# A linear-attention layer with experts on eight cores: the key state of three head groups as one batch, with its operands exchanged

## The chip, the cores and the metric

The kernel runs on the 8 cores of one Trainium2 chip. Each core computes 128 of the 1024 rows of the output, with no exchange between cores. The metric is the device time in microseconds of the slowest core.

## What is computed

The reference is one layer: `x + attention(layernorm(x))`, then `x + experts(layernorm(x))`, for x of 1024 x 256. Cut to what matters here:

```python
# H = 16 heads, DK = DV = 128, M = 64 slots
q, k = rope(hs @ Wq.T), rope(hs @ Wk.T); v = hs @ Wv.T
s = clip(hs @ Ws1.T @ Ws2.T + bs2, -32, 32)          # per head, T x M
z = cumlogsumexp(s, axis=time); es = exp(s); enz = exp(-z)
A  = tril(q @ k.T) * scale
ok = enz * (A @ es)                                   # T x M
qv = softmax(ok)
o  = tril((qv * enz) @ es.T) @ v
out = (rmsnorm(o) * g_norm * silu(hs @ Wg.T)) @ Wo.T
```

For the rows of one core, `A @ es` splits into the core's own 128 rows and all rows before them. The rows before enter as a state, for each head `S = sum over t of k[t]^T es[t]`, 128 x 64. This key state is what the change touches. The values enter in the same manner, but by the feature state `E = sum of h[t]^T es[t]` of the normalised rows, to which Wv is applied once for each group. All inputs are float32. The second half is a mixture of 7 experts and one shared expert.

## The kernel before

A core holds its own chunk of 128 rows as slot 0 and the chunks before it as slots 1 to 7 (chunks that lie behind it are zero and their exponentials are switched off). The 16 heads go in 4 groups of 4 heads (`NG`, `G`), and the work is 32 steps: step `n = 8 g + s` is slot s of group g (`STEPS`, `NC` = 8).

In each step TensorE projects the keys of slot n (`keys`, L477, three terms of a split into fp32r high and low parts, 128 x 512) into one of two banks; VectorE rotates them by two products (L773, L776 in `rotate_keys`) into two tiles rk, and GpSimd adds the two (L1290 in `add_keys`) into `k[n % 2]`, or into `k_own` for slot 0. TensorE also makes the slot logits (`slot_logits`, L491) of the next slot; VectorE clips them (L788), and ScalarE takes the exponentials twice, into an fp32r tile es2 (L1075) and a float32 tile es (L1076). GpSimd makes the low part of es (L1299) and adds es to a running sum (L1307).

One step later `add_state(n - 1)` adds slot n - 1 to the states. L502 is the key state: for each of the four heads the keys (128 x 128) are the loaded weights and the head's exponentials (64 columns) move; each float32 matmul is two records in a trace, so eight per slot. It accumulates over the seven slots in `S_bank`. L512 is the feature state, six fp32r matmuls of 256 columns. In the next group's first step `take_S` on VectorE scales the bank into S (L803), and `take_E` on ScalarE copies the features.

Between these lie the stages of attention, by two hand-written tables: `MIDDLE` has a step's stages before the logits, `END` those after the states, each with a number of groups that it is back (1: the group before). `FIRST_MIDDLE` and `FIRST_END` are those of group 0, and `TAIL` what is left at the end. Each engine goes through the same tables in its own queue, in order. The stages named below are: `cum`, the cumulative sum of the exponentials (L582, L585) and its reciprocal; `q`, `k_turn`, `a`, the own block's queries, turned keys and products; `ok open` and `ok` (L591, L597), own block and state part of ok; `p`, `w2`, `o open`, `o`, the softmax's way to the output; `og_back` and `wo`, the output projection, whose four sums VectorE adds to x (L878); `v` and `gate`, projections of the own rows (L563, in group 0 L558); `values_sum` (L573), the feature state times Wv, with weights of 64 columns (a head's feature state), 128 moving columns (Wv), and heads at partitions 0 and 64 of the bank in turn. Stages use three banks in turn.

The weights of v and gate are split for fp32r through one tile vg2: ScalarE copies the high part (`projection_hi`, L1061) at the end of steps 2 and 4 of a group, VectorE the low part (`projection_lo`, L782) at the end of steps 3 and 5, by the table `SPLITS`. For gate, `projection_hi` waits on `v_full`, the end of v's matmuls. The next group's key weights are split likewise; GpSimd makes half of the low part at the end of step 6 (L1276).

In the opening the rows arrive in five lots; `rows2` turns the third lot on TensorE (L441), after which ScalarE and VectorE split it, and keys of step 2 read it. `keep_busy` (L636) issues matmuls of ones. SyncE issues all loads. After the attention the experts run (L679, L704).

## Time and profile before

| | |
|---|---|
| median of 3 runs | 210.89 us (210.61 to 211.13) |
| profiled execution, own time | 211.69 us |
| its span on the slowest core (core 1) | 209.8 us |
| spans of the 8 cores | 205.5 to 209.8 us |
| mean granted clock | 0.992 on cores 1 and 7, 0.999 to 1.000 on the others |
| TensorE matmul busy | 197.8 us (94%) |
| VectorE, GpSimd, ScalarE busy | 140.4, 113.0, 84.2 us |
| key state L502, 224 records | 28.5 us busy |
| feature state L512, 168 records | 26.9 us busy |
| keys L477, 186 records | 50.4 us busy |

The span runs from the first to the last instruction of a core; the execution's own time has 1.9 us more around it. The busy share is the share of the span in which an engine has an instruction under way. Matmuls overlap, so that the mean duration of one is longer than its share of the busy time; the distance between two starts says what one costs in a row.

### The profile page before, as it was taken

What the parts mean: (1) busy time and instruction counts of PE and PEld (TensorE: products, weight loads), DVE (VectorE), ACT (ScalarE), POOL (GpSimd) and SP (SyncE); (2) the same over time, 40 slices, a digit from 0 to 9 for tenths busy, and PEclk for the clock granted to TensorE, in tenths of its full rate; (3) what the DMA queues carried; (4) which work ended last, traced back from release to release, by engine and by line L of the source; (5) the groups of instructions that cost most, each with busy time, mean ns of one, the idle gap of its engine ahead of it and who ended that gap; (6) DMA issues with size and microseconds to landing.
All of it is one profiled execution on the core that took longest, in us unless ns stands there. A gap on an engine that the chain in (4) does not pass through costs nothing.

```text
span 209.8 us, 3752 instructions; the slowest of 8 cores (205.5 to 209.8 us)
## 1 busy us (share of the span) xinstructions
PE 197.8 (94%) x1343; PEld 174.4 (83%) x1343; DVE 140.4 (67%) x265; ACT 84.2 (40%) x210; POOL 113.0 (54%) x141
## 2 busy tenths in 40 slices
PE   7939899889999999999999999999999899999994
PEld 7724797778988989898899989889988777999982
DVE  1681877658977759697886768888648766542344
ACT  2443974334207363321527540334362143038430
POOL 3490797599267777824687792368779202100000
PEclk9997999999999999999999999999999999999999
DMA  5999306200148000321900023000000019900000
GB/s 115 282 274 342 123 3 251 100 5 27 75 123 330 0 3 0 123 77 58 389 8 3 0 97 106 0 2 0 3 2 0 3 45 312 371 27 0 3 0 25
DMA packets 6498, 19.44 MB, mean 93 GB/s; under 512 B 648, under 2 KB 2416, under 8 KB 6480
## 3 DMA queue, kind: packets, MB, share of 16 engines
q1 hardware_dynamic: 6480, 19.20, 27.1%
q8 instruction: 11, 0.18, 0.3%
q14 instruction: 7, 0.06, 0.1%
HBM read 19.07 MB, written 0.13 MB: 92 GB/s over the span
## 4 chain that ended last, share of the span: by engine, by line
PE 72%; DVE 9%; DMA 5%; issue 5%; POOL 4%; ACT 3%; SPq 2%; POOLq 0%; DVEq 0%; ACTq 0%
PE bank L477 14%; PE bank L502 9%; PE bank L512 8%; PE bank L679 7%; DMA wv<-wv_in 5%; PE bank L534 3%; PE bank L563 3%; PE bank L704 3%; PE bank L558 2%; PE bank L630 2%; PE bank L491 2%; PE bank L619 2%; PE bank L525 2%; PE bank L606 2%; PE bank L597 2%
## 5 line engine op out<-in xcount | busy, mean ns | idle before, releaser
L477 PE MATMUL bank<-wk,hT 128*128 128x512 f32 x186 | 50.4, 405 | 0.2 <-ACT hT L1035 0.2
L1290 POOL TENSOR_TENSOR k<-rk,rk 128x512 f32<-128x512 f32 x28 | 37.1, 1323 | 7.9 <-DVE rk L776 7.9
L477 PEld LDWEIGHTS bank<-wk,hT 128*128 128x128 f32 x186 | 33.0, 188 | 8.1 <-issue 1.2
L773 DVE TENSOR_TENSOR rk<-bank,turns_s 128x512 f32<-128x512 f32 x32 | 22.0, 687 | 22.0 <-PE bank L477 21.9
L502 PE MATMUL bank<-es,k 128*128 128x64 f32 x224 | 28.5, 270 | 0.8 <-POOL k L1290 0.8
L502 PEld LDWEIGHTS bank<-es,k 128*128 128x128 f32 x224 | 27.4, 192 | 1.7 <-issue 0.8
L1075 ACT ACTIVATE es<-sclip,first_s 128x256 fp32r<-128x256 f32 x28 | 14.3, 511 | 34.9 <-DVE sclip L788 21.0
L1299 POOL TENSOR_TENSOR es<-es,es 128x256 fp32r<-128x256 f32 x28 | 22.7, 811 | 10.1 <-ACT es L1076 10.0
L512 PE MATMUL bank<-es,h 128*128 128x256 f32 x168 | 26.9, 295 | 0.0
L512 PEld LDWEIGHTS bank<-es,h 128*128 128x128 f32 x168 | 21.8, 190 | 0.0
L776 DVE TENSOR_TENSOR rk<-bank,turns_s 128x512 f32<-128x512 f32 x32 | 21.7, 679 | 0.0
L1307 POOL TENSOR_TENSOR acc<-acc,es 128x256 f32<-128x256 f32 x24 | 17.6, 733 | 0.0
L1076 ACT ACTIVATE es<-sclip,first_s 128x256 f32<-128x256 f32 x28 | 13.9, 498 | 0.0
L788 DVE TENSOR_SCALAR sclip<-bank 128x256 f32<-128x256 f32 x32 | 13.3, 414 | 0.6 <-PE bank L491 0.5
L491 PE MATMUL bank<-w,s 96*128 96x256 f32 x32 | 10.9, 341 | 1.7 <-DVE sclip L788 1.0
L636 PE MATMUL bank<-ones 128*128 128x128 f32 x76 | 11.4, 311 | 1.1 <-POOL neghalf L1332 1.1
L636 PEld LDWEIGHTS bank<-ones 128*128 128x128 f32 x76 | 10.9, 225 | 1.1 <-POOL neghalf L1332 1.1
L1314 POOL TENSOR_TENSOR qT<-rq 128x512 f32<-128x512 f32 x4 | 5.1, 1277 | 12.0 <-DVE rq L823 12.0
L1290 POOL TENSOR_TENSOR k_own<-rk,rk 128x512 f32<-128x512 f32 x4 | 5.3, 1336 | 8.7 <-DVE rk L776 8.7
L563 PE MATMUL bank<-vg,hT 128*128 128x512 f32 x36 | 9.4, 396 | 0.0
L491 PEld LDWEIGHTS bank<-w,s 96*128 96x128 f32 x32 | 6.1, 189 | 4.0 <-DVE sclip L788 1.4
L878 DVE SCALAR_TENSOR_TENSOR xs<-bank,rstd,xs 128x256 f32<-128x256 f32 x16 | 7.7, 483 | 1.7 <-PE bank L630 1.0
(175 smaller groups left out, 361.0 us busy)
## 6 DMA issues: line engine op xcount, KB each, us to landing
wm_b<-wmoe SPq DMA_DIRECT2D x5, 768.0 KB, 10.4
wm_a<-wmoe SPq DMA_DIRECT2D x3, 768.0 KB, 7.1
wk_raw<-wk_in SPq DMA_DIRECT2D x4, 512.0 KB, 5.0
wv<-wv_in SPq DMA_DIRECT2D x4, 512.0 KB, 7.9
wq<-wq_in SPq DMA_DIRECT2D x4, 512.0 KB, 7.0
wg<-wg_in SPq DMA_DIRECT2D x4, 512.0 KB, 3.6
wo<-wo_in SPq DMA_DIRECT2D x4, 512.0 KB, 6.2
xs<-x_in SPq DMA_DIRECT2D x3, 256.0 KB, 6.8
```

The lines of the kernel that those rows point to most:

```text
L477: last = pe.matmul(k_bank[n % 2][:], hT[:, a, kt, s * P:(s + 1) * P], wk[g % 2][:, b, kt, :], start=(a + b + kt == 0), stop=(b == 1 and kt ...
L491: pe.matmul(sl_bank[:, 0:GM], s96[:, s * P:(s + 1) * P], w96[:, g * GM:(g + 1) * GM], start=True, stop=True).then_inc(sl_full, 1)
L502: last = pe.matmul(S_bank[:, h * M:(h + 1) * M], k[n % 2][:, h * DH:(h + 1) * DH], es[n % 2][:, h * M:(h + 1) * M], start=(s == 1 and h == ...
L512: last = pe.matmul(E_bank[:, kt * GM:(kt + 1) * GM], h2[:, a, s - 1, kt * P:(kt + 1) * P], es2[n % 2][:, b], start=(s == 1 and kt + a + b ...
L563: last = pe.matmul(bk[:], hT[:, a, kt, 0:P], vg2[:, b, kt, :], start=(a + b + kt == 0), stop=(b == 1 and kt == KT - 1))
L636: pe.matmul(dst[:, 0:P], ones[:], ones[:], start=True, stop=True)
L679: last = pe.matmul(dst[:, (i * KT + mt) * P:(i * KT + mt + 1) * P], matrix(2 * j + i, w)[:, kt, mt * P:(mt + 1) * P], rhs(i, kt), start=(k ...
L773: dve.tensor_tensor(rk[n % 2][0][:].rearrange("p (h s d) -> p h s d", h=G, s=2), src, cs, ALU.mult)
L776: dve.tensor_tensor(rk[n % 2][1][:].rearrange("p (h s d) -> p h s d", h=G, s=2), src[:, :, ::-1, :], sn, ALU.mult).then_inc(k_read, 1)
L1290: pool.tensor_tensor(dst[:], rk[n % 2][0][:], rk[n % 2][1][:], ALU.add).then_inc(k_ready, 1)
L1299: pool.tensor_tensor(es2[n % 2][:, 1], es[n % 2][:], es2[n % 2][:, 0].bitcast(F32), ALU.subtract).then_inc(es_lo, 1)
L1307: pool.tensor_tensor(acc[g % 2][:], acc[g % 2][:], es[n % 2][:], ALU.add).then_inc(acc_ready, 1)
```

## The change

1. **Key state in groups 0 to 2.** The seven slots are no longer added one by one. A new stage `S_sum` runs in the first step of the next group, before `values_sum`: for each of seven slots and four heads the exponentials (128 x 64) are the loaded weights and the keys (128 columns) move, two heads on partitions 0 to 63 and two on 64 to 127. That gives the state turned. VectorE scales it into `St`, a stage `S_turn` turns it by two transposes one step later, and ScalarE copies it to S. Group 3 keeps the old form (`add_keys_state`), at the same place.
2. **Keys and exponentials are kept**: eight tiles k and eight tiles es instead of two. The first product of the rotation goes straight to k, and GpSimd adds the second in place; k_own becomes k[0].
3. **A third bank for keys** in groups 0 to 2: the bank that S took.
4. **The tables.** `cum`, `ok`, `w2`, `o`, `og_back`, `q`, `k_turn`, `p`, `a`, `es_turn`, and `v` move one step later; `gate` and `wo` stay. `SPLITS` is unchanged. In the opening, `rows2` moves ahead of `v`.
5. Tiles are placed differently, some over each other, to make room.

```diff
-        MIDDLE = ((("cum", 1),), (("ok open", 1), ("ok", 1)), (), (("w2", 1), ("o open", 1)),
-                  (("o", 1),), (("og_back", 1),), (), (("wo", 1), ("wo more", 1)))
+        MIDDLE = ((), (("cum", 1), ("S_turn", 1)), (("ok open", 1), ("ok", 1)), (), (("w2", 1), ("o open", 1)),
+                  (("o", 1),), (("og_back", 1),), (("wo", 1), ("wo more", 1)))
-        END = ((("q", 0), ("values_sum", 1)), (("k_turn", 0),), (("p", 1), ("a", 0)), (("es_turn", 0),), (("v", 0),), (),
-               (("gate", 0),), ())
+        END = ((("S_sum", 1), ("values_sum", 1)), (("q", 0),), (("k_turn", 0),), (("p", 1), ("a", 0)), (("es_turn", 0),),
+               (("v", 0),), (("gate", 0),), ())
...
-        FIRST_MIDDLE = ((), (("feat0", 0), ("v", 0), ("rows2", 0)), (("rows3", 0), ("feat1", 0)), (("rows4", 0), ("feat2", 0)),
+        FIRST_MIDDLE = ((), (("feat0", 0), ("rows2", 0), ("v", 0)), (("rows3", 0), ("feat1", 0)), (("rows4", 0), ("feat2", 0)),
...
+        LAST_THREE = NC * HERE
+        def k_bank(n):
+            return k_banks[n % 3] if n < LAST_THREE else k_banks[n % 2]
+        def last_in_bank(n):
+            return n - 3 if n < LAST_THREE + 2 else n - 2
...
-                if n >= 2:
-                    pe.wait_ge(k_read, n - 1)
+                if last_in_bank(n) >= 0:
+                    pe.wait_ge(k_read, last_in_bank(n) + 1)
...
             def add_state(n):
                 g, s = divmod(n, NC)
+                if g == HERE:
+                    add_keys_state(n)
                 if s == 1 and g > 0:
-                    pe.wait_ge(S_ready, g)
                     pe.wait_ge(E_ready, g)
                 pe.wait_ge(es_ready, n + 1)
-                pe.wait_ge(k_ready, n + 1)
-                for h in range(G):
-                    last = pe.matmul(S_bank[:, h * M:(h + 1) * M], k[n % 2][:, h * DH:(h + 1) * DH],
-                                     es[n % 2][:, h * M:(h + 1) * M],
...
+                elif name == "S_sum":
+                    pe.wait_ge(es_ready, (g + 1) * NC)
+                    pe.wait_ge(k_ready, (g + 1) * NC)
+                    for s in range(1, NC):
+                        for h in range(G):
+                            at_m = M * (h % 2)
+                            last = pe.matmul(bk[at_m:at_m + M, h // 2 * DH:(h // 2 + 1) * DH],
+                                             es_tile(g * NC + s)[:, h * M:(h + 1) * M], k[s][:, h * DH:(h + 1) * DH],
+                                             start=(s == 1 and h < 2), stop=(s == PRE and h >= 2), skip_group_check=True)
+                    last.then_inc(S_done, 1)
+                elif name == "S_turn":
+                    pe.wait_ge(St_ready, g + 1)
+                    turn(bk, St, NPAIR).then_inc(S_turned, 1)
...
             def rotate_keys(n):
...
+                if n >= NC:
+                    dve.wait_ge(*((kt_full, n // NC) if s == 0 else (S_done, n // NC)))
...
-                dve.tensor_tensor(rk[n % 2][0][:].rearrange("p (h s d) -> p h s d", h=G, s=2), src, cs, ALU.mult)
+                dve.tensor_tensor(k[s][:].rearrange("p (h s d) -> p h s d", h=G, s=2), src, cs, ALU.mult)
...
-                pool.tensor_tensor(dst[:], rk[n % 2][0][:], rk[n % 2][1][:], ALU.add).then_inc(k_ready, 1)
+                pool.tensor_tensor(k[s][:], k[s][:], rk[n % 2][:], ALU.add).then_inc(k_ready, 1)
```

How the instructions stand on TensorE around the first step of group 1 (bank, k, es and the like are the tiles; L numbers are each kernel's own). Before, L502 is the key state, L512 the feature state, L534 q, L573 values_sum:

```order
L512 MATMUL bank<-es_0,h 128x256 x6
L477 MATMUL bank<-wk,hT 128x512 x6
L582 MATMUL bank<-es_own,msk_r 128x256 x2
L585 MATMUL bank<-acc,ones_r 128x256 x2
L491 MATMUL bank<-w,s 128x256
L502 MATMUL bank<-es,k 128x64 x4
L512 MATMUL bank<-es_1,h 128x256 x6
L534 MATMUL bank<-hTo,wq 128x128 x8
L573 MATMUL bank<-wv,ET 64x128 x8
L477 MATMUL bank<-wk,hT 128x512 x6
```

And now, where L573 is `S_sum`, L539 the feature state, L613 values_sum, L622 and L625 `cum`, and L552 `S_turn`:

```order
L496 MATMUL bank<-wk,hT 128x512 x6
L510 MATMUL bank<-w,s 128x256
L539 MATMUL bank<-es_1,h 128x256 x6
L573 MATMUL bank<-k,es 64x128 x28
L613 MATMUL bank<-wv,ET 64x128 x8
L496 MATMUL bank<-wk,hT 128x512 x6
L622 MATMUL bank<-es_own,msk_r 128x256 x2
L625 MATMUL bank<-acc,ones_r 128x256 x2
L552 MATMUL bank<-first_s,St 128x128 x2
L510 MATMUL bank<-w,s 128x256
L561 MATMUL bank<-hTo,wq 128x128 x8
L496 MATMUL bank<-wk,hT 128x512 x6
```

The slots have lost their four matmuls, 28 stand together ahead of the value sum, and `cum` follows the next keys.

TensorE from `v` to `gate` in group 1, before (both are L563, L477 keys, L525 og_back):

```order
L563 MATMUL bank<-vg,hT 128x512 x6
L477 MATMUL bank<-wk,hT 128x512 x6
L525 MATMUL bank<-first_s,og 128x128 x4
L491 MATMUL bank<-w,s 128x256
L502 MATMUL bank<-es,k 128x64 x4
L512 MATMUL bank<-es_0,h 128x256 x6
L477 MATMUL bank<-wk,hT 128x512 x6
L491 MATMUL bank<-w,s 128x256
L502 MATMUL bank<-es,k 128x64 x4
L512 MATMUL bank<-es_1,h 128x256 x6
L563 MATMUL bank<-vg,hT 128x512 x6
```

And now (L659 is `o`, L603 v and gate, L552 og_back):

```order
L552 MATMUL bank<-first_s,es_own 128x128 x2
L496 MATMUL bank<-wk,hT 128x512 x6
L659 MATMUL bank<-v,w2T 128x128 x4
L510 MATMUL bank<-w,s 128x256
L539 MATMUL bank<-es_0,h 128x256 x6
L603 MATMUL bank<-vg,hT 128x512 x6
L496 MATMUL bank<-wk,hT 128x512 x6
L552 MATMUL bank<-first_s,og 128x128 x4
L510 MATMUL bank<-w,s 128x256
L539 MATMUL bank<-es_1,h 128x256 x6
L603 MATMUL bank<-vg,hT 128x512 x6
```

Two projections of keys, two logits and two feature states stood between v and gate; now there is one of each.

ScalarE at the same place, before (L1147 the squares of o, L1075 and L1076 the exponentials, L1112 v's copy, L1061 the high part of gate's weights, L1155 og_back):

```order
L1147 ACTIVATE w2T,ssq<-bank 128x128 [waits og_ready]
L1147 ACTIVATE w2T,ssq<-bank 128x128 x3
L1075 ACTIVATE es_1<-sclip,first_s 128x256 [waits acc_ready,state_done,clip_ready]
L1076 ACTIVATE es<-sclip,first_s 128x256
L1112 ACTIVATE v<-bank 128x512 [waits o_full,v_full]
L1061 ACTIVATE vg<-wg 128x1024 [waits v_full,wg_here]
L1155 ACTIVATE ogT_first<-bank,gn_half 128x512 [waits og_t_full,half_ready]
L1075 ACTIVATE es_0<-sclip,first_s 128x256 [waits acc_ready,state_done,clip_ready]
```

And now (L1172 the copy of es_turn, L1103 the high part, L1197 the squares, L1116 and L1121 the exponentials):

```order
L1172 ACTIVATE esT<-bank 128x256 [waits w2_full,es_t_full]
L1103 ACTIVATE vg<-wg 128x1024 [waits v_full,wg_here]
L1197 ACTIVATE w2T,ssq<-bank 128x128 [waits og_ready]
L1197 ACTIVATE w2T,ssq<-bank 128x128 x3
L1116 ACTIVATE es_0<-sclip,first_s 128x256 [waits state_done,clip_ready]
L1121 ACTIVATE es<-sclip,first_s 128x256 [waits acc_ready,S_done]
L1162 ACTIVATE v<-bank 128x512 [waits o_full,v_full]
L1205 ACTIVATE ogT_first<-bank,gn_half 128x512 [waits og_t_full,half_ready]
```

The high part of gate's weights, which waits on `v_full`, stood behind the squares and the exponentials; now it stands ahead of them.

## Rows read from the trace of the kernel before

**Rows 1.** Busy time by stretch, core 1: us, PE, PEld, DVE, ACT, POOL, PEclk, DMA

```profile
57.80:96.10 38.30, 38.26 (x268) 34.72 (x266) 29.34 (x49) 15.58 (x37) 25.18 (x28) 1.00 0.25 90
...
134.40:171.00 36.60, 35.44 (x251) 31.56 (x248) 26.27 (x42) 13.14 (x34) 23.18 (x26) 1.00 0.00 1
```

**Rows 2.** Timeline, core 1, TensorE: start us, us busy, engine, line, what

```profile
69.52 1.00 PE L502 MATMUL bank<-es,k 128*128 128x64 f32 x8
...
70.33 0.96 PE L512 MATMUL bank<-es,h 128*128 128x256 f32 x6
...
65.15 0.38 PE L525 MATMUL bank<-first_s,pnz 128*128 128x128 f32 x2
```

**Rows 3.** Timeline, weight loads of values_sum in step 16 and of the keys behind it

```profile
95.05 0.90 PEld L573 LDWEIGHTS bank<-wv,ET 128*64 128x64 f32 x16
...
96.13 1.22 PEld L477 LDWEIGHTS bank<-wk,hT 128*128 128x128 f32 x6 [0.17 <-issue]
```

**Rows 4.** The opening: one stretch, and timeline of v and of keys of step 2

```profile
15.00:20.00 5.00, 4.40 (x13) 2.38 (x13) 0.30 (x1) 0.88 (x2) 1.19 (x1) 0.66 0.99 331
...
15.60 3.49 PE L558 MATMUL bank<-wv,hTo 128*128 128x512 f32 x4 [3.32 <-DMA wv<-wv_in]
...
20.26 1.93 PE L477 MATMUL bank<-wk,hT 128*128 128x512 f32 x6 [0.17 <-ACT hT L1035]
```

**Rows 5.** Timeline from keys of step 6 to cum in group 0

```profile
42.55 1.65 PE L477 MATMUL bank<-wk,hT 128*128 128x512 f32 x6
...
44.86 1.08 PE L502 MATMUL bank<-es,k 128*128 128x64 f32 x8 [0.54 <-POOL k L1290]
...
49.76 1.30 POOL L1276 TENSOR_TENSOR wk<-wk_raw,wk 128x512 fp32r<-128x512 f32 x1
...
50.54 1.55 PE L477 MATMUL bank<-wk,hT 128*128 128x512 f32 x6
...
52.81 0.51 PE L585 MATMUL bank<-acc,ones_r 128*128 128x256 f32 x2 [0.48 <-DVE acc L797]
```

**Rows 6.** Timeline of group 1, steps 3 to 8

```profile
70.06 1.51 DVE L782 TENSOR_TENSOR vg<-wv,vg 128x1024 fp32r<-128x1024 f32 x1
...
76.75 1.53 PE L477 MATMUL bank<-wk,hT 128*128 128x512 f32 x6
...
77.44 1.05 ACT L1061 ACTIVATE vg<-wg 128x1024 fp32r<-128x1024 f32 x1
...
80.27 1.55 PE L477 MATMUL bank<-wk,hT 128*128 128x512 f32 x6
...
81.98 0.68 DVE L773 TENSOR_TENSOR rk<-bank,turns_s 128x512 f32<-128x512 f32 x1
...
83.39 1.55 PE L563 MATMUL bank<-vg,hT 128*128 128x512 f32 x6
...
84.97 0.60 ACT L1117 ACTIVATE sg<-bank 128x512 f32<-128x512 f32 x1 [0.42 <-PE bank L563]
...
89.59 0.41 DVE L788 TENSOR_SCALAR sclip<-bank 128x256 f32<-128x256 f32 x1
...
90.97 0.40 PE L582 MATMUL bank<-es_own,msk_r 128*128 128x256 f32 x2
```

**Rows 7.** Timeline of group 3, steps 28 to 31

```profile
151.48 0.28 ACT L1147 ACTIVATE w2T<-bank 128x128 f32<-128x128 f32 x1 [2.30 <-DVE og L869]
...
152.70 0.20 POOL L1324 TENSOR_TENSOR den<-ssq,epssum 128x4 f32<-128x4 f32 x1 [0.49 <-ACT w2T L1147]
...
153.37 1.52 PE L477 MATMUL bank<-wk,hT 128*128 128x512 f32 x6
...
156.29 1.29 POOL L1290 TENSOR_TENSOR k<-rk,rk 128x512 f32<-128x512 f32 x1 [0.89 <-DVE rk L776]
...
157.96 1.00 PE L502 MATMUL bank<-es,k 128*128 128x64 f32 x8
...
161.38 1.07 PE L502 MATMUL bank<-es,k 128*128 128x64 f32 x8 [0.26 <-POOL k L1290]
```

More of the change, by code:

```diff
@@ L116, in build @@
         hTo = sb(ctx, "hTo", [P, KT, P])
-        ws1_s = sb(ctx, "ws1_s", [P, 2, KT, P], F32R)
-        w96_raw = sb(ctx, "w96_in", [96, H * M])
+        opening = ExitStack()
+        ws1_s = sb(opening, "ws1_s", [P, 2, KT, P], F32R)
+        w96_raw = sb(opening, "w96_in", [96, H * M])
+        opening.close()
+        V = sb(ctx, "V", [P, NPAIR * DH])
+        pnz = sb(ctx, "pnz", [P, GM])
+        enz = sb(ctx, "enz", [P, GM])
+        okz = sb(ctx, "okz", [P, GM])
+        okd = sb(ctx, "okd", [P, GM])
+        pexp = sb(ctx, "pexp", [P, GM])
         w96 = sb(ctx, "w96", [96, H * M], F32R)
@@ L138, in build @@
         wo = [sb(ctx, f"wo{i}", [P, G, D]) for i in range(2)]
-        rk = [[sb(ctx, f"rk{i}_{j}", [P, GW]) for j in range(2)] for i in range(2)]
-        k = [sb(ctx, f"k{i}", [P, GW]) for i in range(2)]
-        k_own = sb(ctx, "k_own", [P, GW])
+        ffn = ExitStack()
+        hn2 = sb(ffn, "hn2", [P, D])
+        h2T = sb(ffn, "h2T", [P, KT, P])
+        prT = sb(ffn, "prT", [NE, P])
+        ffn.close()
+        rk = [sb(ctx, f"rk{i}", [P, GW]) for i in range(2)]
+        k = [sb(ctx, f"k{i}", [P, GW]) for i in range(NC)]
         sclip = [sb(ctx, f"sclip{i}", [P, GM]) for i in range(2)]
-        es = [sb(ctx, f"es{i}", [P, GM]) for i in range(2)]
+        es = [sb(ctx, f"es{i}", [P, GM]) for i in range(NC)]
         es2 = [sb(ctx, f"es2_{i}", [P, 2, GM], F32R) for i in range(2)]
@@ L284, in build @@
         run = [x for n in range(STEPS) for x in at(MIDDLE, n) + at(END, n)] + list(TAIL)
-        read_out = {"cum": (enz_ready, 1), "values_sum": (V_ready, 1), "ok open": (okz_ready, 1), "p": (pT_ready, 2),
+        read_out = {"cum": (enz_ready, 1), "values_sum": (V_ready, 1), "S_sum": (St_ready, 1), "S_turn": (S_ready, 1), "ok open": (okz_ready, 1), "p": (pT_ready, 2),
                     "w2": (w2T_ready, 1), "o open": (ssq_ready, 1), "og_back": (ogT_ready, 1), "wo": (wo_added, 4, 2),
@@ L459, in keys @@
                     for kt in range(KT):
-                        last = pe.matmul(k_bank[0][:], hTo[:, kt, :], wk_raw[:, kt, :], start=(kt == 0), stop=(kt == KT - 1))
+                        last = pe.matmul(k_bank(0)[:], hTo[:, kt, :], wk_raw[:, kt, :], start=(kt == 0), stop=(kt == KT - 1))
                     last.then_inc(k_full, 1)
@@ L476, in keys @@
                     for kt in range(KT):
-                        last = pe.matmul(k_bank[n % 2][:], hT[:, a, kt, s * P:(s + 1) * P], wk[g % 2][:, b, kt, :],
+                        last = pe.matmul(k_bank(n)[:], hT[:, a, kt, s * P:(s + 1) * P], wk[g % 2][:, b, kt, :],
                                          start=(a + b + kt == 0), stop=(b == 1 and kt == KT - 1))
@@ L492, in slot_logits, with add_keys_state @@
                           w96[:, g * GM:(g + 1) * GM], start=True, stop=True).then_inc(sl_full, 1)
-            def add_state(n):
-                g, s = divmod(n, NC)
-                if s == 1 and g > 0:
-                    pe.wait_ge(S_ready, g)
-                    pe.wait_ge(E_ready, g)
+            def add_keys_state(n):
+                s = n % NC
+                if s == 1:
+                    pe.wait_ge(k_read, LAST_THREE)
                 pe.wait_ge(es_ready, n + 1)
@@ L501, in add_state @@
                 for h in range(G):
-                    last = pe.matmul(S_bank[:, h * M:(h + 1) * M], k[n % 2][:, h * DH:(h + 1) * DH],
-                                     es[n % 2][:, h * M:(h + 1) * M],
+                    last = pe.matmul(S_bank[:, h * M:(h + 1) * M], k[s][:, h * DH:(h + 1) * DH],
+                                     es_tile(n)[:, h * M:(h + 1) * M],
                                      start=(s == 1 and h == 0), stop=(s == PRE and h == G - 1), skip_group_check=True)
                 last.then_inc(S_done, 1)
+            def add_state(n):
+                g, s = divmod(n, NC)
+                if g == HERE:
+                    add_keys_state(n)
+                if s == 1 and g > 0:
+                    pe.wait_ge(E_ready, g)
+                pe.wait_ge(es_ready, n + 1)
                 if n in (LOTS[1][0], LOTS[2][0], LOTS[3][0], LOTS[4][0]):
@@ L909, in _ @@
                 rotate_keys(n)
-                if n % NC > 0:
-                    for name, g in at(MIDDLE, n):
-                        stage(name, g)
+                for name, g in at(MIDDLE, n):
+                    stage(name, g)
                 if n == 0:
@@ L930, in _ @@
                         weigh(g)
-                if n % NC == 0 and n > 0:
-                    take_S(n // NC - 1)
-                    for name, g in at(MIDDLE, n):
-                        stage(name, g)
                 if n % NC == NC - 1:
```

60 lines of the change are left out of this document (30 added, 30 removed).

## The prediction, made before the changed kernel ran

> **What bounds the kernel now.** I read the stages first: in the stretch from 57.80 to 96.10 us, which is one group of heads, TensorE is busy for 38.26 of 38.30 us, while VectorE has 29.34, GpSimd 25.18 and ScalarE 15.58 [rows 1]. The third group looks the same; in the last one (134.40 to 171.00) TensorE is busy 35.44 of 36.60 us. So work taken off TensorE in the middle groups is worth its own length, until another engine's chain is longer. The opening has a price of its own on this core, told below.
>
> **The key state, old form.** In a step, the first matmul of the key state starts at 69.52 and the first of the feature state at 70.33 [rows 2]: a slot costs 0.81 us, eight instructions of 64 moving columns, 0.10 us each. Seven slots a group make 5.7 us.
>
> **The key state, new form.** A value sum (`values_sum`) is already written as the new batch is: weights of 64 columns, 128 moving columns, outputs on the lower and the upper 64 partitions in turn. Its 16 weight loads take 0.90 us, 0.056 us each [rows 3]. The batch has 7 x 4 x 2 = 56 instructions, thus 56 x 0.056 = 3.15 us. From the first load to the next shape there are 1.08 us with 0.17 of idle [rows 3]; that switch exists already, because the batch stands right before the value sum. By the ends of the rows a batch is at least 56 x 0.048 = 2.7 us (if the 0.77 us from first to last load start is what repeats) and at most 56 x 0.0675 = 3.8 us. I take 3.15, the rate of the loads.
> The Trainium skill (TensorEngine Tiling (Array Packing), Performance Considerations) says that where the moving side has at most 64 columns, swapping the two operands and tiling by columns gives up to 2x. By it a batch would be 5.7 / 2 = 2.85 us, and the sum below would be 0.9 us lower; the trace has 3.15, nearly that.
> The turned result must be turned back: two transposes, 0.38 us at the most by the busy time of two such [rows 2]; I take 0.3. The scaling copy St replaces the old copy of S on VectorE, and the ScalarE copy of S has the whole of q and one key projection as cover. If that cover were gone it would be some 0.4 us.
>
> **The opening.** `rows2` moves ahead of `v`. Before, TensorE idles 3.32 us for v's weights, runs v in 3.49 us, with the granted clock at a mean of 0.66 from 15 to 20 us, and only then turns the rows; keys start at 20.26, after another 0.17 of wait [rows 4]. The transposes, some 0.35 us, now lie in the idle time, and the wait behind them goes: 0.5 us gained.
>
> **Group 0.** Seven slots leave: 5.7 us. The wait of 0.54 us for GpSimd's key sum goes with them [rows 5], as no slot waits for its own keys any more. The running sum `cum` waited 0.48 us for the low part of the sums [rows 5]; it moves a step later, where this is long ready. But there is a chain that does not shrink: from keys of step 6 (start 42.55) over rotation, clip, exponential and GpSimd's sums to the low half of the next key weights, which ends at 49.76 + 1.30 = 51.06, that is 8.5 us [rows 5]. TensorE's way from 42.55 to the third term of the keys of step 8, which needs it (50.54 + 0.9), is 8.9 us, and becomes 8.9 - 0.54 - 2 x 0.81 = 6.7. So 1.8 us of new wait, less 0.1 for hand-offs that shorten: 1.7. Group 0: -5.7 - 0.5 - 0.5 + 1.7 + 3.15 + 0.3 = -1.55.
>
> **Groups 1 and 2.** `v` moves from step 4 to step 5 while `gate` stays in step 6, and ScalarE and VectorE still split gate's weights at the old places. On ScalarE that split waits for v's matmuls, and now stands ahead of the norm's squares and of the next exponentials. The chain from v's end: split high 1.05, low 1.51, then rotation, clip, exponentials, the gate's half, rotation, four additions and clip. The part from the rotation at 81.98 to the end of the clip at 90.00 takes 8.0 us, 0.42 of it idle [rows 6]: 7.6. With 0.2 for hand-offs: 10.4 us. TensorE's way over the same stretch, v's end (76.75) to the end of keys (90.97), is 14.2; one step of keys, logits and states (80.27 to 83.39, 3.1) now lies ahead of v, and two key states of 0.81 leave: 9.5. The next logits wait for that clip: 0.9 us of new wait. Before, there was slack: the clip's end at 90.00 lay 1 us before 90.97. A group is worth -5.7 + 3.15 + 0.3 + 0.9 = -1.35, twice -2.7. The third key bank costs nothing and saves nothing by itself; VectorE is late by less than a step elsewhere.
>
> **Group 3.** Its key states stay in the old form. Here GpSimd is behind already: the state of step 30 waits 0.26 for its keys [rows 7]. The squares (1.2 us, from 151.48 to GpSimd's 152.70) now wait for v and for the split: 1.05 + 1.2, then GpSimd's row from 152.70 to 157.58 without its 0.89 idle, 4.0, together 6.25 us from v's end to those keys. TensorE gets there in 4.6 (153.37 to 157.96). So 1.65 of wait where 0.26 was: +1.4.
>
> **Sum.** -0.5 - 1.55 - 2.7 + 1.4 = -3.35 against the profiled execution, which took 211.69 (span 209.8): 208.3. The median shown is 210.89, 0.8 below it, so **207.5**.
>
> **The rivals.**
> *The waits do not come* (or stay under half): then 3.5 us of the 4.9 of new waits (1.7 + 1.8 + 1.4) fall away: 204.0. For it: my chains are strung from rows that stood apart. Against it: each is a semaphore that the order shows.
> *The clock stays up.* Core 1 has 3.32 us of idle before v; with transposes in it the granted clock may not fall from full to half (2.4 to 1.2 GHz). The mean of 0.66 over 5 us is 1.7 us of clock lost [rows 4]; some 1.5 us better: 206.0. Against it: 2.9 us of idle are still there in two pieces.
> *VectorE and GpSimd become the bound* in groups 1 to 3: if each step's chain is 0.3 us longer than I have it, over 8 steps and three groups perhaps 2 us: 209.5.
> *The two halves do not pair* (the other side). Here one mechanism decides: the batch runs two neighbouring heads on the two halves of the columns at a time. If an alternation after every two instructions spoils that, where the value sum changes after four, each instruction costs the 0.10 us of the full-width form: 5.7 us a batch, 2.55 more, 7.65 for three; no wait hides it, since `values_sum` stands behind it: 215.1. The point of balance is the gain of 3.35 shared by three batches, 1.1 each: a batch over 4.3 us makes the change a loss. Against it: the value sum has the same form [rows 3].
> The Trainium skill (TensorE: Matmul & The Clock Gate, Part 3: Packing small matmuls) holds that weight loads overlap running matmuls only where the row group differs; here all use the 128 rows. By that rule every load would stand alone, and this rival would come about. The trace speaks against it, with 0.056 us an instruction.
> *The change doesn't do what it says*: the order shows 28 matmuls in one place and none in the slots of groups 0 to 2, so I give this nothing.
>
> **How the numbers follow.** My forecast 0.50; no waits 0.20; clock 0.09; another engine the bound 0.13; no pairing 0.08. About 0.3% (0.6 us) is what a measurement of this kernel can tell from no change. Slower: no pairing 0.08 and a little of another engine, 0.09. Same: 0.05, the far end of the latter. Faster: 0.86. The range reaches from the no-wait case, 204.0 less a little, to that of another engine with a little for the batch at its upper bound, 203.8 to 210.0; outside lie no pairing and the ends of others, some 0.17.
>
> **What would show it.** The batch: 28 matmuls (56 records) at the first step of a group, 3.15 us from first load to the value sum; over 4.3 would prove me wrong on the sign. Keys of step 8 with an idle of 1.7 us on TensorE, released by the low half of wk on GpSimd. In groups 1 and 2 an idle of 0.9 us before the logits in step 16 and 24, with clip as releaser, and the length of a group 36.95 instead of 38.3. In group 3 a wait of 1.65 for k. If TensorE shows no such idle time, the first rival holds; if VectorE is over 90% busy in a group, the third.

## The result, and the profile of the changed kernel

Timed in turn with the kernel before on the same chip, the changed kernel is **slower**: 213.8 and 214.8 us, against a median of 210.85 us for the kernel before, a ratio of 1.0165 with an interval of [1.0122, 1.0207]. The ratio leaves out its four slower runs: one of 215.2 us, and three of 225 to 226 us in which one or two pairs of cores show a mean clock of 0.84 to 0.86 over the whole run. The forecast was 207.5 us and the range 203.8 to 210.0, so the prediction has the wrong sign.

Spans and clocks come first. The columns are the core, its time from first to last instruction, and its mean granted clock:

```profile
core 0: 211.5 us, clock 0.960
core 1: 209.2 us, clock 0.967
core 2: 205.2 us, clock 0.990
core 3: 207.3 us, clock 0.984
core 4: 211.9 us, clock 0.960
...
core 7: 210.1 us, clock 0.968
```

All cores run the same program, yet they differ by 6.7 us, and the order follows the clock: the less of it, the longer the span. In the kernel before, only cores 1 and 7 lost any clock worth naming, in the opening (spans 205.5 to 209.8). The clock record of the trace gives each piece at half clock (1.2 instead of 2.4 GHz), as start and length in us:

```
before  core 1: 15.2, 3.4          core 7: 15.9, 3.4          others: none
after   core 0: 44.5, 6.8   160.5, 10.2     core 4: 45.0, 6.8   161.0, 10.2
        core 1: 35.5, 3.4   158.4, 10.2     core 5: 34.8, 3.4   157.7, 10.2
        core 2: none        156.9,  3.4     core 6: 46.3, 3.4   158.9, 10.2
        core 3: 15.4, 3.4   158.8,  3.4     core 7: 36.3, 3.4   159.2, 10.2
```

From core 2 (3.4 us of half clock, span 205.2) to cores 0 and 4 (17.0 us, 211.7 on average) the span grows by 6.5 us for 13.6 us of half clock: **0.48 us lost for each microsecond at half clock**. Carried back to none, the span would be about 203.6 us. This is an estimate from three of the eight cores of one execution; of the other five, four lie within 1 us of that line and core 5 1.7 us below it.

What does TensorE do before the clock falls? Here are windows of core 4: the stretch, its length, busy time of PE, PEld, DVE, ACT and POOL with instructions, granted clock, DMA share and GB/s:

```profile
30.00:35.00 5.00, 3.17 (x17) 2.22 (x16) 4.13 (x8) 2.12 (x4) 5.00 (x6) 1.00 0.79 290
...
40.00:45.00 5.00, 2.96 (x16) 2.11 (x15) 3.88 (x8) 1.74 (x5) 5.00 (x6) 1.00 0.02 5
45.00:50.00 5.00, 4.28 (x25) 3.86 (x27) 2.57 (x4) 1.68 (x4) 3.41 (x4) 0.50 0.28 105
...
155.00:160.00 5.00, 3.13 (x21) 2.56 (x21) 4.14 (x7) 2.90 (x10) 4.43 (x6) 1.00 0.00 0
160.00:165.00 5.00, 4.50 (x26) 4.20 (x25) 2.66 (x2) 0.42 (x1) 2.21 (x3) 0.60 0.01 3
165.00:170.00 5.00, 5.00 (x24) 4.90 (x24) 0.89 (x3) 0.60 (x1) 0.00 (x0) 0.50 0.00 0
```

Each fall of this core follows a stretch in which TensorE is busy for only about 3 of 5 us, and the price is paid in the work that comes next. Not every such stretch brings one: the first, from 30 to 35 us, did nothing on this core, but on cores 1, 5 and 7 the clock fell at about 35 us. The timeline of the same core names the idle times (start, us busy, line, operands, and in brackets the idle time and its releaser):

```profile
34.65 0.36 PE L510 MATMUL bank<-w,s 96*128 96x256 f32 x1 [1.83 <-DVE sclip L830]
...
45.73 1.22 PE L496 MATMUL bank<-wk,hT 128*128 128x512 f32 x2 [2.77 <-POOL wk L1326]
...
159.56 1.08 PE L521 MATMUL bank<-es,k 128*128 128x64 f32 x8 [1.86 <-POOL k L1332]
```

The second and third are waits that the prediction named, for the low half of the key weights before keys of step 8 and for k before the state of step 30. The first was 0.95 us on core 2 of the kernel before; it has doubled:

```profile
36.07 0.36 PE L491 MATMUL bank<-w,s 96*128 96x256 f32 x1 [0.95 <-DVE sclip L788]
```

The rest of the change did what it was to do. The batch on core 2, with the instructions around it (first weight loads, then matmuls), answers to [rows 3]:

```profile
83.35 0.55 PEld L539 LDWEIGHTS bank<-es,h 128*128 128x128 f32 x4
84.04 3.04 PEld L573 LDWEIGHTS bank<-k,es 128*64 128x64 f32 x56
87.04 0.96 PEld L613 LDWEIGHTS bank<-wv,ET 128*64 128x64 f32 x16
```

```profile
84.04 3.28 PE L573 MATMUL bank<-k,es 128*64 128x128 f32 x56
87.14 1.09 PE L613 MATMUL bank<-wv,ET 128*64 128x128 f32 x16
```

It takes 3.1 us from its start to the value sum. One group of heads on core 2, in answer to the first of [rows 1], is now this long:

```profile
51.00:88.20 37.20, 35.98 (x270) 31.47 (x269) 28.47 (x48) 15.77 (x38) 25.22 (x28) 1.00 0.26 93
```

The group is 1.1 us shorter, and TensorE idles in it for 1.2 us where it idled for 0.04. Most of that is one wait:

```profile
75.00 0.66 PE L552 MATMUL bank<-first_s,og 128*128 128x128 f32 x4 [0.88 <-ACT w2T L1197]
```

VectorE (28.47 of 37.20 us) is not the bound.

### The profile page after: what moved, and what is told of

The parts are those of the page before. It is cut to its first block and busy times, and to the rows that moved or that the text cites. A ratio compares the mean times of both kernels' runs of the same rounds, so it can differ in the third digit from the quotient of the medians.

```text
span 211.9 us, 3748 instructions; the slowest of 8 cores (205.2 to 211.9 us)
## 1 busy us (share of the span) xinstructions
PE 194.9 (92%) x1349; PEld 170.4 (80%) x1349; DVE 137.5 (65%) x265; ACT 84.5 (40%) x213; POOL 112.7 (53%) x141
## 5 line engine op out<-in xcount | busy, mean ns | idle before, releaser
L1332 POOL TENSOR_TENSOR k<-k,rk 128x512 f32<-128x512 f32 x32 | 42.0, 1313 | 22.2 <-DVE rk L818 22.1
L496 PE MATMUL bank<-wk,hT 128*128 128x512 f32 x186 | 51.2, 409 | 2.8 <-POOL wk L1326 2.8
L815 DVE TENSOR_TENSOR k<-bank,turns_s 128x512 f32<-128x512 f32 x32 | 21.9, 685 | 12.6 <-PE bank L496 12.4
L539 PE MATMUL bank<-es,h 128*128 128x256 f32 x168 | 26.5, 297 | 0.0
L1116 ACT ACTIVATE es<-sclip,first_s 128x256 fp32r<-128x256 f32 x28 | 14.3, 509 | 27.9 <-DVE sclip L830 19.6
L539 PEld LDWEIGHTS bank<-es,h 128*128 128x128 f32 x168 | 23.3, 201 | 0.2
L818 DVE TENSOR_TENSOR rk<-bank,turns_s 128x512 f32<-128x512 f32 x32 | 21.7, 678 | 0.0
L1349 POOL TENSOR_TENSOR acc<-acc,es 128x256 f32<-128x256 f32 x24 | 20.9, 869 | 0.0
L1121 ACT ACTIVATE es<-sclip,first_s 128x256 f32<-128x256 f32 x28 | 13.9, 496 | 0.0
L573 PE MATMUL bank<-k,es 128*64 128x128 f32 x168 | 11.5, 302 | 0.0
L676 PEld LDWEIGHTS bank<-ones 128*128 128x128 f32 x76 | 10.4, 217 | 1.2 <-POOL neghalf L1374 1.1
L573 PEld LDWEIGHTS bank<-k,es 128*64 128x64 f32 x168 | 10.8, 155 | 0.5 <-issue 0.2
L603 PE MATMUL bank<-vg,hT 128*128 128x512 f32 x36 | 10.2, 422 | 0.0
L521 PE MATMUL bank<-es,k 128*128 128x64 f32 x56 | 8.1, 292 | 2.0 <-POOL k L1332 1.9
L521 PEld LDWEIGHTS bank<-es,k 128*128 128x128 f32 x56 | 7.7, 212 | 2.7 <-issue 2.3
```

The lines of the kernel that those rows point to most:

```text
L496: last = pe.matmul(k_bank(n)[:], hT[:, a, kt, s * P:(s + 1) * P], wk[g % 2][:, b, kt, :], start=(a + b + kt == 0), stop=(b == 1 and kt == ...
L521: last = pe.matmul(S_bank[:, h * M:(h + 1) * M], k[s][:, h * DH:(h + 1) * DH], es_tile(n)[:, h * M:(h + 1) * M], start=(s == 1 and h == 0) ...
L539: last = pe.matmul(E_bank[:, kt * GM:(kt + 1) * GM], h2[:, a, s - 1, kt * P:(kt + 1) * P], es2[n % 2][:, b], start=(s == 1 and kt + a + b ...
L573: last = pe.matmul(bk[at_m:at_m + M, h // 2 * DH:(h // 2 + 1) * DH], es_tile(g * NC + s)[:, h * M:(h + 1) * M], k[s][:, h * DH:(h + 1) * D ...
L676: pe.matmul(dst[:, 0:P], ones[:], ones[:], start=True, stop=True)
L815: dve.tensor_tensor(k[s][:].rearrange("p (h s d) -> p h s d", h=G, s=2), src, cs, ALU.mult)
```

## The experiments

Three theories stood after the result. **A**: the mechanisms of the prediction hold, but its waits let TensorE's clock fall to half, and that is the loss. **B**: the batch itself, dense with half-width matmuls, or the smaller amount of TensorE's work, pulls the clock down. **C**: the waits cost their own length and no more.

### Filling the waits: e1, e2, e3

`fill` writes dummy products into a stage bank that is free at that time. e1 has all four edits, e2 the two in group 3 alone, e3 the two in group 0 alone.

```diff
+            def fill(count, name, g):
+                bk = begin(name, g)
+                for _ in range(count):
+                    pe.matmul(bk[:, 0:P], ones[:], ones[:], start=True, stop=True)
 # keys: before the low half of wk, n == NC
+                        fill(10, "S_sum", 0)
 # slot_logits: before clip_ready, n == 6
+                    fill(6, "es_turn", 0)
 # add_keys_state: before es_ready, n == STEPS - 2
+                    fill(6, "ok open", HERE)
 # cum of group 3: before acc_lo
+                        fill(2, "ok open", g)
```

> Theory A (the granted clock): the changed kernel loses its gain because TensorE's clock falls to half, 1.2 of 2.4 GHz, for 6.8 to 10.2 us at a time behind its new waits (1.84 us before the logits of slot 6, 2.78 us before the low half of keys of step 8, 1.86 us before the key state of slot 30). Dummy matmuls of about 0.21 us each stand in these waits (6, 10, 6, and 2 before the last group's own sums), less than the waits are long, so they add no length of their own. By A the half clock is gone from both stretches (group 0, 30 to 50 us, and group 3, 155 to 172 us), the slowest core ends near 205 us and the median at 205 to 207 us, ratio 0.970 to 0.985. Rival B (the batches of 54 and 56 matmuls of half the array's width pull the clock down, or the smaller number of TensorE's instructions does): the clock falls as before, and the time stays at 213 to 220. Rival C (the waits' own length is what costs, not the clock): 213 to 214 and no slower executions.

Measured: 208.2 us, ratio **0.9842 [0.980, 0.9884]** to the kernel before. No core has a piece at half clock:

```profile
core 0: 205.0 us, clock 1.000
...
core 4: 204.3 us, clock 1.000
core 5: 206.3 us, clock 1.000
...
core 7: 205.8 us, clock 1.000
```

The windows of core 4 again, now with the dummies in:

```profile
30.00:35.00 5.00, 4.59 (x34) 4.14 (x33) 4.19 (x8) 2.03 (x5) 4.64 (x5) 1.00 0.38 105
40.00:45.00 5.00, 4.60 (x34) 4.10 (x33) 3.93 (x6) 2.00 (x5) 5.00 (x7) 1.00 0.01 3
155.00:160.00 5.00, 4.01 (x34) 3.66 (x32) 2.65 (x4) 0.42 (x1) 3.58 (x4) 1.00 0.00 0
160.00:165.00 5.00, 5.00 (x46) 4.46 (x46) 3.25 (x6) 1.41 (x3) 0.00 (x0) 1.00 0.02 3
```

The edit only adds work, and the time falls from above the kernel before to 1.6% below it. C can't explain that, and neither can the first half of B, as the batches are unchanged. Its second half, too little work, isn't excluded yet, since the dummies are work; e10 decides it. The ratio itself came out just inside what A expected, the time just outside (208.2 for 205 to 207).

> Only the last group's two waits are filled (6 and 2 dummy matmuls). Theory A: the 10.2 us piece of half clock behind 157 to 161 us is gone on all cores and the pieces of group 0 stay; since 10.2 us at half clock delay by up to 5 us, the time falls by 3 to 5 us against the changed kernel's 213.8, to 209 to 211. B and C: no change within 0.5%.

Measured: 209.8 us, ratio 0.993 [0.9893, 0.9967]. As expected, no piece is left in group 3, and pieces of 3.4 us are left in group 0, on six of eight cores.

> Only group 0's two waits are filled (6 and 10 dummy matmuls). Theory A: the pieces of half clock between 34 and 52 us (3.4 to 6.8 us on seven of eight cores) are gone, those of group 3 stay; the time falls by 1.5 to 3 us against 213.8, to 211 to 212.5. B and C: no change within 0.5%.

Measured: 210.8 us, ratio 0.9898 [0.9849, 0.9947], a little below the expected 211 to 212.5. No piece lies in group 0. In group 3 four cores still lose clock, one of them for 10.2 us. Runs differ in how many cores are hit: seven of twelve lie between 207.9 and 210.8 us, and four, in each of which a core has a mean clock of 0.975 or less, between 212.4 and 214.7. The ratio counts none of those four, so it flatters e3. Even so, either stretch alone holds a good part of the loss.

### Less work and no batch: e4

```diff
 # the kernel before, add_state
-                for h in range(G):
+                for h in range(G if g == NG - 1 or s == 1 else 0):
```

> The kernel before with 18 of the 21 key state updates of groups 0 to 2 left out (the output's key part is then incomplete), nothing put in their place, all banks, tables and waits as before. 18 x 0.81 = 14.6 us of TensorE go. It tells whether less work on TensorE alone is worth its length. If TensorE's own length were all that counts: 196.3 us. Theory A: the other engines now set the steps (VectorE is busy 29.3 of 38.3 us and GpSimd 25.2), waits of TensorE appear in groups 1 and 2 and the clock falls there too, so much less is gained: 199 to 204 us, with pieces of half clock on most cores. Rival B (the batch lowers the clock): no half clock outside the opening, 196 to 199 us.

Measured: ratio 0.958 [0.9515, 0.9645], the lowest run at 201.8 us; spans of 196.8 to 200.7. So 14.6 us of TensorE's work are worth some 9 us. On five cores a piece of 3.4 us at half clock lies at 37.7 to 39.5 us, in a kernel **without any batch**, which speaks against B's first half. On core 6, which escaped, it is easy to see what stands there:

```profile
35.20 0.36 PE L491 MATMUL bank<-w,s 96*128 96x256 f32 x1 [1.84 <-DVE sclip L791]
...
40.16 0.95 PE L515 MATMUL bank<-es,h 128*128 128x256 f32 x6 [1.45 <-POOL k L1293]
```

They are waits in group 0 again. Core 0, whose clock fell at 39.5 us, has the first of them too, with 1.85 us, up to 37.95. My expectation missed in groups 1 and 2: there the waits stay at 0.2 and 0.65 us and the clock stays up. The middle groups bear having less work; group 0, where GpSimd has the opening's rows as well, doesn't.

### Moving the work that is waited for: e5, e6, e7

e5 moves the split of gate's weights a step later (ScalarE to the end of step 5, VectorE to step 6). e6 gives both low halves of group 1's key weights to VectorE at the end of step 5. e7 does both.

```diff
 # e5, ScalarE
-                if n > NC and n % NC in SPLITS:
-                    projection_hi(SPLITS[n % NC], n // NC)
+                if n > NC and n % NC in (2, 5):
+                    projection_hi("v" if n % NC == 2 else "gate", n // NC)
 # e5, VectorE
+                if n > NC and n % NC == 6:
+                    projection_lo("gate", n // NC)
...
-                if n > NC and (n - 1) % NC in SPLITS:
-                    projection_lo(SPLITS[(n - 1) % NC], n // NC)
+                if n > NC and n % NC == 3:
+                    projection_lo("v", n // NC)
 # e6, VectorE (its keys_lo then makes both halves for group 1)
...
-                if n % NC == 4 and n // NC + 1 < NG:
+                if n % NC == (4 if n > NC else 5) and n // NC + 1 < NG:
                     keys_lo(n // NC + 1)
 # e6, GpSimd
-                if n % NC == 6 and n // NC + 1 < NG:
+                if n > NC and n % NC == 6 and n // NC + 1 < NG:
```

> The changed kernel with the splitting of the gate's weights moved: its ScalarE copy from the end of step 4 (where it waits for the projection v, which the change moved to step 5, and stands ahead of the squares) to the end of step 5, VectorE's part from step 5 to step 6, ahead of the gate's projection. Theory A with this cause of the last group's wait: the wait of 1.86 us before the key state of slot 30 shrinks to under 0.5 us, the 0.88 us before og_back in groups 1 and 2 goes too, the piece of 10.2 us at half clock in group 3 is gone or at most 3.4 us on few cores, and group 0 is as in the changed kernel; 208 to 211 us against its 213.8. Rival: the squares were not held by the split, the wait stays, no change within 0.5%.

Measured: 216.0 us, ratio 1.0247 [1.0196, 1.0299], a miss. The wait before slot 30 is gone, but a larger one stands before gate's matmuls in groups 1 and 2 (core 3):

```profile
78.88 2.90 PE L603 MATMUL bank<-vg,hT 128*128 128x512 f32 x6 [2.65 <-DVE vg L824]
...
119.38 2.70 PE L603 MATMUL bank<-vg,hT 128*128 128x512 f32 x6 [2.64 <-DVE vg L824]
```

Behind these waits come pieces of 3.4 us at half clock, at 77 to 82 us on all eight cores and at 118 to 122 us on seven, in two groups where the changed kernel had none. That is the test of A in the other direction: a wait put in brings the fall with it. Group 3 still has 6.8 us of half clock on seven cores, now behind two short waits that stand close together in the own sums. That these two together bring the fall was not tested by itself; the kernel before has the second of them alone (0.85 us) and no fall.

```profile
164.41 0.47 PE L622 MATMUL bank<-es_own,msk_r 128*128 128x256 f32 x2 [0.78 <-DVE es_own L835]
165.73 0.51 PE L625 MATMUL bank<-acc,ones_r 128*128 128x256 f32 x2 [0.85 <-DVE acc L839]
```

> The changed kernel with both low halves of group 1's key weights taken on VectorE at the end of step 5 (where it is idle for 2.04 us), instead of one on VectorE in step 4 (1.47 us, ahead of slot 5's clip, for which the logits of slot 6 wait 1.84 us) and one on GpSimd at the end of step 6 (1.26 us, for which keys of step 8 wait 2.78 us). Theory A: both waits shrink to under 1 us, no half clock between 34 and 52 us, group 0 ends 3 to 4 us earlier, group 3 is as in the changed kernel: 207 to 211 us. Rival (GpSimd's own queue is the bound of group 0 and the wait only changes its name, from the weights to the exponentials or the key sums): the time falls by less than 1.5 us.

Measured: 208.7 us, ratio 0.9916 [0.9883, 0.9948], as expected. The wait before the logits of slot 6 is down to 0.45 us and the one before keys of step 8 is gone; 1.59 us for GpSimd's keys stand before the first batch instead. In the profiled run six cores end at 201.8 to 202.7 us, and the two that still have 10.2 us at half clock in group 3 at 208.1 and 205.6.

> Both moves together, no dummy matmuls. Theory A: the waits are gone by work moved instead of covered, so the clock stays at full speed and their length is saved as well: the slowest core ends at 200 to 204 us, the median at 203 to 206 us, ratio 0.965 to 0.98. Rival (the moved work displaces other work on VectorE in group 3 or group 0 and new waits of over 1 us come, with pieces of half clock): 207 to 212 us.

Measured: 213.2 us, ratio 1.0129 [1.0066, 1.0193], above what either side expected. New waits displaced the old, as the rival has it, but in groups 1 and 2: they are those of e5, 2.6 to 2.7 us before the gate, with half clock behind them.

### Undoing one move: e9, e10

If the split must stay where it is, v must come sooner. TensorE does v at the end of step 4 again, as in the kernel before, while ScalarE's copy of it stays in step 5. e10 has this edit and that of e6.

```diff
-        END = ((("S_sum", 1), ("values_sum", 1)), (("q", 0),), (("k_turn", 0),), (("p", 1), ("a", 0)), (("es_turn", 0),),
-               (("v", 0),), (("gate", 0),), ())
+        END = ((("S_sum", 1), ("values_sum", 1)), (("q", 0),), (("k_turn", 0),), (("p", 1), ("a", 0)), (("es_turn", 0), ("v", 0)),
+               (), (("gate", 0),), ())
 # ScalarE
                 for name, g in at(END, n):
-                    stage(name, g)
+                    if name != "v":
+                        stage(name, g)
+                if n > NC and n % NC == 5:
+                    stage("v", n // NC)
```

> The changed kernel with the projection v of groups 1 to 3 back at the end of step 4 on TensorE (ScalarE's copy of v stays in step 5), so that the gate's copy on ScalarE, which waits for v and stands ahead of the four squares, is through before the squares are due. The run with the split a step later put its own wait of 2.65 us before the gate in its place, so it told nothing of the squares; this one does. Theory A with this cause: the squares end some 2 us earlier, GpSimd's den and rstd with them, the waits of 1.86 us before the key state of slot 30 and of 0.88 us before og_back go (each to under 0.4 us), and the 10.2 us of half clock in group 3 are gone; the key weights' wait of group 0 and its pieces stay. 208 to 210.5 us. Rival (the squares are late for another reason, VectorE's og or the output o): the waits stay within 0.3 us of what they were, 212.5 to 215.

Measured: 207.8 us, ratio 0.9897 [0.9838, 0.9955]. The wait for k in group 3 falls from 1.86 to 0.61 us, a little above the 0.4 that was expected, the one before og_back goes, and no core has half clock in group 3. This shows that the move of v caused both.

> The same, with both low halves of group 1's key weights on VectorE at the end of step 5 as in the run that measured 208.7 us with spans of 201.8 to 202.7 us on the cores without half clock. Both long waits are then gone by moved work. Theory A: no piece of half clock in group 3 and few elsewhere, all cores at 199 to 202 us, median 202 to 205 us, ratio 0.96 to 0.975. Rival (some other wait of over 1.5 us, the 1.59 us before the first batch for GpSimd's key sum above all, takes their place for the clock): 206 to 209 us.

Measured: **203.6 us, ratio 0.9700 [0.9646, 0.9755]**, the fastest of all, with all cores alike:

```profile
core 0: 200.4 us, clock 1.000
core 1: 201.5 us, clock 1.000
...
core 4: 200.2 us, clock 1.000
```

What is left of waits (core 1) is short but for one of 1.59 us before the first batch, and no clock falls behind that:

```profile
33.73 0.36 PE L510 MATMUL bank<-w,s 96*128 96x256 f32 x1 [0.46 <-DVE sclip L831]
...
45.30 3.28 PE L573 MATMUL bank<-k,es 128*64 128x128 f32 x56 [1.59 <-POOL k L1336]
...
67.03 1.66 PE L603 MATMUL bank<-vg,hT 128*128 128x512 f32 x6 [0.28 <-DVE w2T L911]
...
153.09 1.07 PE L521 MATMUL bank<-es,k 128*128 128x64 f32 x8 [0.61 <-POOL k L1336]
```

A kernel with the change's batch and without its waits beats both. It also settles B: the batch and the amount of TensorE's work are those of the changed kernel, and the clock stays up.

### The batch and the bank: e8, e11, e12

These price single terms. e8 and e11 are e1 with one edit each, so that the clock stays out of it; e12 is e10 with the batch in the old form.

```diff
 # e8, S_sum
-                        for h in range(G):
+                        for h in (0, 2, 1, 3):
 # e11
-            return k_banks[n % 3] if n < LAST_THREE else k_banks[n % 2]
+            return k_banks[n % 2]
-            return n - 3 if n < LAST_THREE + 2 else n - 2
+            return n - 2
 # e12, S_sum (its result goes straight to S; S_turn is gone)
...
-                            last = pe.matmul(bk[at_m:at_m + M, h // 2 * DH:(h // 2 + 1) * DH],
-                                             es_tile(g * NC + s)[:, h * M:(h + 1) * M], k[s][:, h * DH:(h + 1) * DH],
+                            last = pe.matmul(bk[:, h * M:(h + 1) * M], k[s][:, h * DH:(h + 1) * DH],
+                                             es_tile(g * NC + s)[:, h * M:(h + 1) * M],
```

> The kernel with both stretches filled by dummy matmuls (median 208.2), with the heads of each slot in the batch taken in the order 0, 2, 1, 3 instead of 0, 1, 2, 3, so that two neighbouring matmuls go to the same half of the columns in half of the cases, and the halves alternate in the other half. If a batch's short time (3.1 us for 56 matmul records and their loads, 0.055 us each) comes from neighbours on different halves: each batch takes some 1.2 to 1.5 us more (half of the pairs at the prediction's 0.10 us or more instead of 0.055), 3.6 to 4.5 us in all: 211.5 to 213. If it comes from the form alone (64 columns) and the order doesn't matter: 208.2, same within 0.3%.

Measured: 207.6 us, ratio 0.9885 [0.9841, 0.993], not different from e1; the batch's matmuls take 3.33 us for 3.28. The order of the halves doesn't matter.

> The kernel with both stretches filled by dummy matmuls (ratio 0.984), with the keys back on two banks in all groups, the third left empty. The prediction priced the third bank at nothing in itself, since keys of a step wait for VectorE's reading of two steps before in no row. By it: the same, ratio 0.980 to 0.988. Rival: with TensorE's keys of a step issued earlier against VectorE than before, the two banks bind at the batch (VectorE's rotation of the first step stands behind it), about 0.5 us a group: 0.987 to 0.995.

Measured: 207.6 us, ratio 0.9898 [0.9836, 0.9961], against e1's 0.9842 [0.980, 0.9884]. The point is in the rival's range, but the two intervals overlap and the runs can't decide it. The trace helps: on core 2 it is 37.2 us from one batch to the next (46.9, 84.0 and 121.2 us) with two banks, and the same 37.2 us in the changed kernel with three. The third bank is worth nothing in groups 1 and 2.

> The version with ratio 0.97 (v in step 4, key weights on VectorE), with the batch still in one piece, but each of its 28 matmuls in the form of the kernel before: the rotated keys loaded (128 x 128) and the exponentials moving (64 columns), into all 128 rows, so that neither the transposition back nor ScalarE's copy of it is needed. It separates what the gathering into a batch is worth from what the exchanged sides are worth. If the slots keep their price of 0.81 us, a batch costs 5.7 us instead of 3.1, and 0.3 to 0.4 us of transposition go: 3 x 2.25 = 6.7 us more, 210.3 us, ratio about 1.00: all the gain lies in the exchanged sides. Rival (a slot's 0.81 us is partly the change to and from its neighbours, which a batch pays once): a batch costs 4 to 4.8 us, and the time is 205 to 208.

Measured: a median of 219.9 us beside 212.6 for the kernel before; there is no interval for it. It is slower than both expectations. Weight loads and matmuls of a batch on core 7, whose clock was 1.000 throughout:

```profile
84.49 6.34 PEld L572 LDWEIGHTS bank<-es,k 128*128 128x128 f32 x56
```

```profile
84.61 6.36 PE L572 MATMUL bank<-es,k 128*128 128x64 f32 x56
```

The batch takes 6.3 us to the value sum, 3.2 more than with the sides exchanged. Core 7 ends at 210.2, e10's cores at 200.2 to 201.5: three times 3.2 us. Gathering by itself gains TensorE nothing: seven slots among other work cost 5.7 us, in one piece 6.3. The gain in work lies in the exchanged sides.

This kernel also loses clock where e10 doesn't. Both wait 1.6 us before the first batch; here five cores then have 10.2 to 13.7 us at half clock. Core 3 of e12, then core 3 of e10:

```profile
40.00:45.00 5.00, 3.46 (x25) 3.06 (x23) 3.93 (x7) 1.30 (x3) 3.51 (x4) 0.99 0.01 3
45.00:50.00 5.00, 5.00 (x25) 5.00 (x25) 0.33 (x1) 0.91 (x2) 2.34 (x3) 0.50 0.00 0
50.00:55.00 5.00, 5.00 (x27) 4.88 (x28) 0.22 (x1) 0.00 (x0) 0.00 (x0) 0.50 0.00 0
```

```profile
40.00:45.00 5.00, 3.40 (x32) 2.92 (x32) 3.93 (x7) 1.72 (x5) 4.05 (x5) 1.00 0.00 0
45.00:50.00 5.00, 5.00 (x70) 4.55 (x67) 1.29 (x3) 1.29 (x3) 2.34 (x3) 1.00 0.12 35
```

Why this batch behind this wait brings the fall on most cores, and the exchanged one on none, stays open; the two were also measured on different chips, which may have a part in it.

## Why the prediction was wrong

- **The waits named: found, with two errors.** k before slot 30 came as forecast (1.65 predicted, 1.86 measured). Keys of step 8 wait for GpSimd's low half, but for 2.8 us where 1.7 was predicted: TensorE's way was 6.55 us of my 6.7, and the chain from keys of step 6 to that half took 9.3 (36.0 to 45.3 us on core 2) where I had 8.4. In groups 1 and 2 the wait of 0.9 us before the logits didn't come. One of 0.88 us came before og_back instead, for the squares on ScalarE (L1197), which the same split of gate's weights holds up. The chain to the clip was about as long as I had it (10.2 us from v's end for my 10.4, core 2), but TensorE, held by og_back, now comes as late as that. That the sizes agree is luck. The bank that og_back takes belongs to work read in that queue, which I hadn't followed. A fourth wait I hadn't named at all: the one before the logits of slot 6, up by 0.9 us.
- **The price of a wait: the step that failed.** Under "Group 0" and "Group 3" I wrote 1.7 and +1.4 and added them up as lengths. Half clock came behind them, up to 17.0 us on a core at 0.48 us each, 8.2 us. With the waits filled (e1), the slowest core ends 5.6 us earlier, at 206.3 instead of 211.9. I had read the clock in the opening, even made a rival of its staying up there, and didn't ask the same of my own new waits. The reason to ask was in the rows: 3.32 us of idle before v, then a mean clock of 0.66 [rows 4]. The Trainium skill (TensorE: Matmul & The Clock Gate, section HAM oscillation) describes the same for a kernel that waits for DMAs: each wait lowers the clock, and the next piece of work starts slow. The waits there are of some 3 to 5 us. Here the releasers are other engines and 1.8 to 2.8 us were enough, and e1 and e5 agree with the page's account in both directions.
- **The sum without the clock.** e1 took 208.2 and its ratio gives -1.6%, 3.3 us; my terms summed to -3.35. That agreement is luck in good part, since two terms are off in opposite ways. From keys of step 2 to keys of step 31, cores without a fall take 136.3 us (e1, core 0) after 139.2 (before, cores 1 and 2): -2.9, where I had -1.55 - 2.7 = -4.25. Of the 1.35 missing, 0.5 is in the middle groups, which have 37.2 us each for my 36.95. The rest is group 0, whose waits are 2.0 us longer than I had (0.9 and 1.1, above); what gave back some 1.1 of these is not shown. From keys of step 31 to the end it is +1.5 for my +1.4 (206.9 - 156.5 on core 2 before, 205.0 - 153.1 on core 0 of e1). So the rest, about 1.9 us by subtraction, comes from the opening, where I had 0.5.
- **The opening: the sign right.** Keys of step 2 start at 16.0 to 20.3 us before, at 15.7 to 18.8 after and at 16.2 to 18.0 in e1, one execution each. It is the end of this spread that counts, since the slowest core sets the time, and I had costed one core's transposes only. The rows moved ahead leave TensorE without the long idle; in the changed kernel only core 3 falls to half clock there, where cores 1 and 7 did.
- **The batch: right.** 3.15 us predicted, 3.1 measured. The rival of the halves that don't pair is refuted by e8, as far as the order goes. The rule of the Trainium skill (TensorE: Matmul & The Clock Gate, Part 3) that weight loads overlap only where the row group differs would make it 56 loads that stand alone; the trace has 0.055 us an instruction with one and the same row group. The estimate after TensorEngine Tiling (Array Packing), section Performance Considerations, also of the Trainium skill, was half of the old form's time: measured against the old form in one piece, 6.3 to 3.1, that factor of 2 is there.
- **Third bank: nothing,** as predicted, by the distance of the batches in e11; its timing doesn't decide it.
- **The rivals.** None held a new wait to cost more than its length, and so none reached the time found. The slower side held one mechanism, the batch's price, and the wrong one.

## What to carry to other kernels

Where TensorE is busy throughout and runs at full clock, price each new wait that is longer than the 0.9 us that did no harm here twice: its own length, and what the following work loses if the clock falls to half behind it, 0.48 us for each microsecond in this kernel, up to 8 us on the worst core. To separate the two, fill the wait with dummy matmuls: if the time falls, it was the clock. Filling is a remedy too (-1.6%), but moving the work that is waited for is worth about as much again (-3.0%), as the length then goes with it. When a projection is moved a step, follow every queue that splits its weights: the delay landed two engines away, and moving the split instead (e5) only made another wait.

## What the runs showed that I had not expected

- Waits of 1.8 to 2.8 us among dense work are enough to bring the granted clock to half on most cores, by 3.4 to 10.2 us at a time; single waits of 0.9 us in groups 1 and 2 brought none, but behind two of 0.8 us with 0.5 us of work between them it fell on seven of eight cores (e5) and on five (e7). Which cores are hit changes from run to run, and it differs between cores of one run with waits of the same length.
- 56 matmul records with 128 x 128 weights and 64 moving columns take 6.3 us in one piece, 0.113 us each, but 0.10 us each in slots among the feature state's matmuls [rows 2]. With 64-column weights and 128 moving columns they take 0.055 us each.
- The same wait of 1.6 us is followed by half clock on five cores ahead of the former batch, and on none ahead of the latter.
